# Rotation's sum moved to GpSimd, a norm and a rounding moved to ScalarE, and the start of retention begun inside the core stage

## The diff under test

On POOL, a new `xpos_sum` makes the third step of the rotation, which `xpos` made on DVE. The third norm and the first rounding of quads 0 and 1 go from POOL to ACT (`third_norm`, `rounded_up`); POOL keeps the power factor and makes the bias that ACT's form needs, so the mean is stored negated. The first two slots' query, key and value products on PE and their rotation on DVE are placed in the core's last two rounds, and the second norm's transposes and copy of quad 0 earlier, in another part of a shared tile. DVE's residual of the last quad goes one sequence each behind slots 1 to 4, with its moments behind slot 4; POOL's factors and the bias of quad 0 go behind slots 1, 2 and 5. `magnitudes` moves by one slot.

```diff
         gate = kq[:, 0:2].rearrange("p i b s -> p i (b s)")
-        xnT2 = kq[:, 3:5]
+        xnT2 = [kq[:, 3:5, 2:4, :], kq[:, 3:5, 0:2, :]]
...
                     constant_channels(n + 1)
                 scale_values(n)
             gp.wait_ge(s["vc_ready"], 2 * B)
-            second_factor(NQ - 2)
-            y_factor(NQ - 1)
-
             def stream_bias(g):
 
                 gp.wait_ge(s["xn2_ready"], QUAD * g + QUAD)
                 quad = x[:, QUAD * g:QUAD * g + QUAD, :]
                 gp.tensor_tensor(quad, quad, o_b[:, :].unsqueeze(1).broadcast_to([128, QUAD, D]), ALU.add)\
                     .then_inc(s["xb_ready"], 1)
+
+            def xpos_sum(n):
+
+                gp.wait_ge(s["qk_t"], 2 * n + 2)
+                due(gp, s["prod_ready"], 2 * (n - 3))
+                gp.tensor_tensor(qk[:, n % QUAD], qk1[:, n % 2], qk2[:, n % 2], ALU.add).then_inc(s["qk_ready"], 1)
 
             def outer_product(n):
 
                                      values.unsqueeze(1).broadcast_to([128, XE // 2, XH, XE]), ALU.mult)\
                         .then_inc(s["outer_ready"], 1)
 
+            def third_factor(g):
+
+                quad = slice(QUAD * g, QUAD * g + QUAD)
+                gp.wait_ge(s["ln3_rstd"], g + 1)
+                gp.tensor_tensor(rstd[:, 2, quad], nwt[:, g % 2], nwt[:, 3], ALU.pow).then_inc(s["ln3_pow"], 1)
+                gp.wait_ge(s["ln3_pow"], g + 1)
+                if g < 2:
+                    gp.tensor_tensor(nmr3[:, quad], mv[:, 2, quad, 0], rstd[:, 2, quad], ALU.mult).then_inc(s["nmr3_ready"], 1)
+
             def third_norm(g):
 
-                gp.wait_ge(s["ln3_rstd"], g + 1)
-                gp.wait_ge(s["memset_done"], 3)
-                gp.tensor_tensor(rstd[:, 2, QUAD * g:QUAD * g + QUAD], nwt[:, g % 2], nwt[:, 3], ALU.pow).then_inc(s["ln3_pow"], 1)
-                gp.wait_ge(s["ln3_pow"], g + 1)
+                third_factor(g)
                 due(gp, s["xr_ready"], QUAD * (g - 1))
                 for b in range(QUAD):
                     n = QUAD * g + b
                     gp.tensor_scalar(x3[:, g % 2, b, :], x[:, n, :], mv[:, 2, n, 0:1], rstd[:, 2, n:n + 1],
-                                     ALU.subtract, ALU.mult).then_inc(s["x3_ready"], 1)
-
-            def quantised(g):
+                                     ALU.add, ALU.mult).then_inc(s["x3_ready"], 1)
+
+            def rounded_up(g):
 
                 gp.wait_ge(s["qs_ready"], g + 1)
                 gp.wait_ge(s["x3_ready"], QUAD * g + QUAD)
                     n = QUAD * g + b
                     gp.tensor_scalar(xr[:, g % 2, b, :], x3[:, g % 2, b, :], qs[:, n:n + 1], MAGIC, ALU.mult, ALU.add)\
                         .then_inc(s["xr_ready"], 1)
+
+            def quantised(g):
+
                 due(gp, s["xdT_psum"], g - 1)
                 for b in range(QUAD):
...
             gp.wait_ge(s["w1_loaded"], W1)
             for n in range(B):
                 g, b = n // QUAD, n % QUAD
+                xpos_sum(n)
                 outer_product(n)
-                if n == 0:
+                if n == 1:
+                    y_factor(NQ - 1)
+                    second_factor(NQ - 2)
+                if n == 2:
+                    stream_bias(0)
+                if n == 5:
                     second_factor(NQ - 1)
-                    stream_bias(0)
                 if b == 1 and g + 1 < NQ:
                     stream_bias(g + 1)
+                if b == 1 and g >= 2:
+                    third_factor(g - 2)
                 if b == 1 and g >= 3:
                     quantised(g - 3)
-                if b == 2 and g >= 2:
-                    third_norm(g - 2)
             quantised(1)
             third_norm(2)
+            rounded_up(2)
             quantised(2)
             for n in range(B):
                 output_scale(n)
                 if n == 0:
                     third_norm(3)
                 if n == 2:
+                    rounded_up(3)
                     quantised(3)
...
+
+            def third_norm(g):
+
+                act.wait_ge(s["nmr3_ready"], g + 1)
+                for b in range(QUAD):
+                    n = QUAD * g + b
+                    act.activation(x3[:, g % 2, b, :], x[:, n, :], ACT.Identity, scale=rstd[:, 2, n:n + 1],
+                                   bias=nmr3[:, n:n + 1]).then_inc(s["x3_ready"], 1)
+
+            def rounded_up(g):
+
+                act.wait_ge(s["qs_ready"], g + 1)
+                act.wait_ge(s["x3_ready"], QUAD * g + QUAD)
+                for b in range(QUAD):
+                    n = QUAD * g + b
+                    act.activation(xr[:, g % 2, b, :], x3[:, g % 2, b, :], ACT.Identity, scale=qs[:, n:n + 1],
+                                   bias=eps[:, 2:3]).then_inc(s["xr_ready"], 1)
...
                 if 1 <= n <= 8:
                     ternary(n - 1)
+                if n == B - 1:
+                    xn2T_copy(0)
                 if 1 <= n <= B:
                     y_squares(n - 1)
                 if 2 <= n < B + 2:
                     turned_values(n - 2)
                 if n >= 3:
                     out_kept(n - 3)
-                if 11 <= n < 11 + QUAD:
-                    xn2(n - 11)
-                if n == B - 1:
-                    act.wait_ge(s["gram_psum"], B)
-                    xn2T_copy(0)
+                if 11 <= n < 13:
+                    xn2(2 * n - 22)
+                    xn2(2 * n - 21)
                 if n >= B + 1:
                     values_kept(n - B - 1)
             for n in range(B):
                         xdT_copy(0)
                     group_log(g - 1)
                     group_factor(g - 1)
+                if b == 2 and g >= 2:
+                    third_norm(g - 2)
+                if b == 0 and g >= 3:
+                    rounded_up(g - 3)
             conv_middle(0)
             retained(NQ - 1)
+            rounded_up(1)
             conv_middle(1)
...
                     .then_inc(s["qk_t"], 1)
                 ve.tensor_tensor(qk2[:, n % 2].rearrange("p k (e r) -> p k e r", r=2), pair_swapped(bk, 0, D),
                                  xs[...].rearrange("p k (e r) -> p k e r", r=2), ALU.mult).then_inc(s["qk_t"], 1)
-                ve.wait_ge(s["qk_t"], 2 * n + 2)
-                due(ve, s["outer_ready"], 2 * (n - 3))
-                ve.tensor_tensor(qk[:, n % QUAD], qk1[:, n % 2], qk2[:, n % 2], ALU.add).then_inc(s["qk_ready"], 1)
...
-            for n in range(B + 3):
+            for n in range(B + 1):
                 if n < B:
                     weights(n)
                 if n + 1 < B:
                     rotated_channels(n + 1)
+                if n == B:
+                    xpos(0)
                 if 1 <= n <= B:
                     gated_values(n - 1)
                 if 5 <= n < B + 1:
                     first_sum(n - 5)
                     if n >= 2 * QUAD and n % QUAD == 0:
                         second_moments(n // QUAD - 2)
-                if n >= B and n < B + 2:
-                    xpos(n - B)
-                if n == B + 2:
-                    for m in range(B - QUAD, B):
-                        first_sum(m)
-                    second_moments(NQ - 1)
+                if n == B:
+                    xpos(1)
...
                 if n + 2 < B:
                     xpos(n + 2)
                 query_products(n)
+                if 1 <= n <= QUAD:
+                    first_sum(B - QUAD + n - 1)
+                if n == QUAD:
+                    second_moments(NQ - 1)
                 if b == 3 and g >= 1:
                     group_factor(g - 1)
                 if b == 0 and g >= 2:
                     second_sum(g - 2)
                     third_moments(g - 2)
-                if b == 2 and g >= 2:
+                if b == 3 and g >= 2:
                     magnitudes(g - 2)
...
             for n in range(B + 3):
+                if n == B - 1:
+                    pe.wait_ge(s["kq_ready"], 2 * B)
+                    xn2_turned(0)
                 if n < B:
                     gram(n)
                 if n + 1 < B:
                     bias_products(n + 1)
                     decay_exponents(n + 1)
-                if n == B - 1:
-                    xn2_turned(0)
                 if 1 <= n <= B:
                     weighted_values(n - 1)
-                if n == B:
+                if n == B - 1:
                     pe.wait_ge(s["wv_ready"], 1)
                     qkv(0)
+                if n == B:
                     qkv(1)
```

More of the change, by code:

```diff
@@ L133, in bass_decoder_block @@
         nw2 = sb("nw2", [128, B])
+        nmr3 = sb("nmr3", [128, 2 * QUAD])
         eps = sb("eps", [128, 7])
@@ L194, in bass_decoder_block @@
             ln2_var ln3_pow ln3_rstd ln_mv ln_stats ln_std mb_ready mb_t memset_done nm_ready
[L195 to L202, removed]
+            nmr3_ready nmr_ready nwx_set o_kept o_psum outer_ready pad_set part_ready pr_abs
```

(15 more changed lines are left out.)

## The program it belongs to

```python
x = x + attn(layernorm(x))                      # selective state-space core with rotary phases, gate, RMS norm
x = x + xattn(layernorm(x), context, context)   # retention, 16 heads of 8
x = x + ffn(layernorm(x))                       # quantised w1, depthwise conv, silu, quantised w2

# in xattn: q and k are turned by xPos
q, k = xpos(q), xpos(k)            # x * cos_s + rot(x) * sin_s
sim = einsum('bhnd,bhsd->bhns', q, k) * decay_mask
ret = einsum('bhns,bhsd->bhnd', sim, v)         # then group norm, gate, out_w, out_b

# in ffn, ahead of each product
scale = 127 / clip(max(abs(x), -1), 1e-5)
xq = clip(round(x * scale), -128, 127) / scale
```

## Baseline

| | |
|---|---|
| time, median of 3 runs | 287.34 us (286.46 to 287.44) |
| the profiled execution's own time | 287.98 us |
| its span | 286.2 us |
| DVE busy | 241.2 us (84%) |
| PE busy | 221.0 us (77%) |
| POOL busy | 173.3 us (61%) |
| ScalarE (ACT) busy | 156.0 us (55%) |
| granted TensorE clock, share of full speed | 0.935 |

### One profiled run, no edit

One profiled execution on the slowest core, in us unless ns is written; L12 is line 12 of the kernel. 1 busy time (PEld: TensorE's weight loads), 2 busy tenths in 40 slices (PEclk: granted clock), 3 DMA queues, 4 the chain that ended last, 5 costly groups with the idle time before them and its releaser, 6 DMA issues.

```text
span 286.2 us, 4584 instructions
## 1 busy us (share of the span) xinstructions
PE 221.0 (77%) x1291; PEld 157.6 (55%) x1299; DVE 241.2 (84%) x598; ACT 156.0 (55%) x373; POOL 173.3 (61%) x232
## 2 busy tenths in 40 slices
PE   0587158998999999999749998699868668587562
PEld 0444054555999998988416654565645234254351
DVE  4488899998777999998868999989996897888953
ACT  1278646876355633544331436073138987679764
POOL 7040006997887888894699757389988259701110
PEclk9999867999999999999979999799979999689867
DMA  7581000000000000000000000000000000010011
GB/s 199 154 227 38 0 2 0 0 2 2 0 2 1 2 0 1 2 0 13 19 9 15 16 18 18 0 11 0 1 0 0 2 0 0 2 34 25 18 37 39
DMA packets 10864, 6.53 MB, mean 23 GB/s; under 512 B 2236, under 2 KB 10198, under 8 KB 10840
## 3 DMA queue, kind: packets, MB, share of 16 engines
q1 hardware_dynamic: 10840, 6.24, 7.8%
HBM read 5.19 MB, written 1.05 MB: 22 GB/s over the span
## 4 chain that ended last, share of the span: by engine, by line
PE 38%; DVE 34%; issue 14%; ACT 5%; POOL 5%; SPq 2%; DMA 1%; DVEq 0%; POOLq 0%; ACTq 0%
PE bank L1252 5%; PE bank L1265 5%; DVE zv L1020 5%; PE bank L1224 5%; PE bank L1165 3%; DVE bcn L886 2%; PE bank L1322 2%; PE bank L1331 2%; PE bank L1234 2%; DVE rotT L1078 2%; DVE hm L1087 2%; DVE zv L1026 1%; DVE zv L913 1%; DVE pjunk L891 1%; DMA nwx<-in_nw_row_dram 1%
## 5 line engine op out<-in xcount | busy, mean ns | idle before, releaser
L404 POOL TENSOR_TENSOR zv<-zv 128x512 f32<-128x512 f32 x32 | 38.6, 1228 | 10.7 <-DVE zv L917 10.6
L1322 PE MATMUL bank<-zv,upper 128*128 128x512 f32 x64 | 31.9, 621 | 5.3 <-POOL zv L404 5.3
L334 POOL TENSOR_TENSOR kq<-rotT,hb_col 64x1024 f32<-64x1024 f32 x16 | 30.4, 1902 | 4.4 <-DVE dcoef L960 1.8
L1020 DVE TENSOR_TENSOR zv<-bank,zv 128x512 f32<-128x512 f32 x32 | 20.7, 682 | 5.1 <-PE bank L1322 5.0
L1331 PEld LDWEIGHTS bank<-ident,zv 128*128 128x128 f32 x128 | 18.0, 209 | 11.8 <-DVE zv L1026 8.0
L945 DVE TENSOR_TENSOR kq<-bank,rotT 64x512 f32<-64x512 f32 x32 | 22.0, 686 | 1.9 <-PE bank L1224 1.4
L557 ACT ACTIVATE dec<-bank 128x512 f32<-128x512 f32 x16 | 9.6, 597 | 25.1 <-PE bank L1236 25.1
L609 ACT ACTIVATE zv<-bank 128x128 f32<-128x128 f32 x16 | 4.4, 275 | 33.1 <-issue 18.9
L441 POOL TENSOR_SCALAR hdq<-hm,wsc 128x1 f32<-128x1 f32 x16 | 4.6, 290 | 28.7 <-DVE hm L1090 28.7
L315 POOL TENSOR_TENSOR rt<-bcn,feat 128x128 f32<-128x128 f32 x16 | 7.5, 471 | 23.6 <-DVE dotq L891 23.6
L1331 PE MATMUL bank<-ident,zv 128*128 128x128 f32 x128 | 19.0, 296 | 3.4 <-DVE zv L1026 3.4
(11 more groups left out here) (249 smaller groups left out, 671.0 us busy)
## 6 DMA issues: line engine op xcount, KB each, us to landing
x<-in_x_dram SPq DMA_DIRECT2D x4, 256.0 KB, 3.7
hbs_row<-in_ctxT_dram SPq DMA_DIRECT2D x16, 64.0 KB, 1.9
out_dram<-xo SPq DMA_DIRECT2D x8, 128.0 KB, 1.8
w<-in_w_dram SPq DMA_DIRECT2D x2, 256.0 KB, 3.0
hb_row<-in_hb_row_dram SPq DMA_DIRECT2D x1, 260.0 KB
hbs_row<-in_hbs_row_dram SPq DMA_DIRECT2D x1, 260.0 KB
w_big<-in_w_big_dram SPq DMA_DIRECT2D x1, 256.0 KB
w_q<-in_w_q_dram SPq DMA_DIRECT2D x1, 256.0 KB, 2.9
```

What stands on the lines that cost most here:

```text
L334: gp.tensor_tensor(kq[rows, :, n % 2, :].rearrange("p (k h) s -> p k h s", k=2), rotT[rows, :, n, :].unsqueeze(2).broadcast_to([D - 2 * RO ...
L404: gp.tensor_tensor(outer[:, n % 2, half_, :].rearrange("p r (h e) -> p r h e", e=XE), keys[:, half_].unsqueeze(3).broadcast_to([128, XE // ...
L1020: ve.tensor_tensor(prod[:, half_, :].rearrange("p r (h e) -> p r h e", e=XE), bank[4 + 2 * (n % 2) + i][:, :].rearrange("p (r h e) -> p r ...
L1322: pe.matmul(bank[4 + 2 * (n % 2) + i][:, :], upper[:, :], half_.rearrange("p r d -> p (r d)"), start=True, stop=True).then_inc(s["csum_psu ...
```

## Timing with the edit

Change in run time: +1.7%.

The changed kernel takes 293.12 us (median; 289.14 to 294.03) where the kernel before takes 286.9 us beside it: 1.0171 times as long, 95% interval 1.0119 to 1.0223. It is slower. The median takes in all four executions; the ratio leaves out one of them (294.03 us), which ran in a slower state of the chip, so the two do not agree to the last digit. The profiled execution took 292.83 us, with a span of 291.0 us. Slots are counted from 0 here, as in the code.

A forecast was written before the change was run, and what follows sets the result against it. The prediction took DVE and POOL together, one waiting for the other, to bound the handover and retention's slots. Head 4 us plus slots 5 us minus 1 us for late roundings gave 8 us, so 279.3 us, between 273.5 and 286.

The forecast's parts named there:

- The head start: Handover from core to retention: first outer product some 5 us earlier, second slot's products some 8 us earlier.
- 4 us remain: Head: what is left of the gain after spread residuals, their moments and factors come back inside slots 1 to 5.
- each plain slot is about 0.35 us shorter: Retention's slots: DVE loses the rotation sum, 0.51 us each; 0.35 us counted for each of 14 slots, 5 us.
- the two terms together: Head and slots of retention: 4 us remaining from the earlier start and 5 us from shorter slots.
- the head's term: Handover to retention: about 4 us remain after the spread work returns in slots 1 to 5.
- The step that failed: POOL's part of a retention slot: 2.27 + 0.6 + about 0.55 is 3.4 us, below 4.02; third norm's move counted nothing.
- The strongest way to the other side: Slots and handover: POOL limits, DVE's sums stretch, TensorE stalls; 4.2 us slots, about 289 us; slower by over 0.5%: 0.13.
- The sum on POOL is worth 5 us by itself: Retention's slots: rotation sum moved from DVE to POOL, 0.35 us for each of 14 slots, 5 us.
- The tail keeps its length: Feed-forward tail after retention: should keep its length.
- 1 us may come back: Late roundings on ScalarE may take back 1 us of the gain.

## Afterwards

### Why the prediction was wrong

Forecast were 279.3 us, between 273.5 and 286; measured were 293.1 us. The main cause of the measured outcome: the change put POOL's small power factors of the norms in front of the outer products that the next slot needs. POOL works its list in order, so it stood still at three of them, for 2.2, 5.7 and 5.4 us, until DVE had ended its slot. PE then idled and DVE waited up to 6.5 us. With only these factors placed one slot later and all else of the change kept, the kernel took 279.5 us instead of 293.1 us; that shows it. The length of a wait does not tell its cost. With the third norm's two factors moved (waits of 5.7 and 5.4 us), next to nothing was gained up to slot 13 (DVE starts it at 208.76 instead of 208.72) and 6.4 us at slot 14; moving the second norm's factor too (2.2 us) brought 4.9 us more (284.5 to 279.5 us). The cost also hangs on the sum: with the rotation's sum back on DVE, the factors cost some 2 us only (289.9 us early, 287.9 us late; 1.0099 and 1.0026 times the time before).

Point by point:

- *The head start, slot 1's products 8 us earlier:* they came 6.6 us earlier (142.70 instead of 149.33). Right in mechanism, 1.4 us too large. The first outer product, which was to be 5 us earlier, was so by 1.8 us (136.26 instead of 138.05), as it then waited for ScalarE's copy of the values.
- *Of that, 4 us remain, and each plain slot is about 0.35 us shorter, 5 us in all:* in the changed kernel the stretch from slot 1 to slot 15 took 81.2 us instead of 69.8. With the three factors later it took 68.4 us, which is close to what the two terms together ask for (69.8 + 4 of returned work - 5, so 68.8 us). That they agree there is luck in part, for two errors cancel. With the factors later and the sum on DVE, the stretch took 76.8 us where the head's term alone asks for 73.8, and the sum's move then brought 8.4 us where 5 were counted. For the kernel as changed they did not hold at all. POOL's part of a slot was sized too small, at 0.6 us for the sum; it took 0.84 us on average.
- *The step that failed:* POOL's slot was added up from busy times, 2.27 + 0.6 + 0.55 = 3.4 us, found to be below the 4.02 us of a slot, and of the rest it said "this mostly keeps POOL from becoming the limit, and I count nothing". POOL's waiting was put at nothing without a reason. What the runs showed in its place: three waits of 13.3 us in all, busy for only 59.8 of 81.9 us, and 12 to 14 us of the kernel's time (293.1 against 279.5 us by the medians, 1.0171 against 0.9738 by the ratios). The order of POOL's list was part of the diff, and it was read as a place for work (power factors "come back inside slots 1 to 5"), never as a place for waits. The question not asked of each moved factor: when does its input exist, and what stands behind it? The diff moves the third norm's factor by one slot to the front, and DVE's moments did not move with it, and it puts the second norm's last factor only one slot behind its moments, which is too early for an engine that runs ahead of DVE.
- *The strongest way to the other side, about 289 us with POOL as the limit:* the right engine and the right direction, but by another road. It was to be POOL's load and its blocking of DVE's sums. With the sum taken off POOL again, the changed kernel still took 289.9 us, slower than before; and with the sum on it POOL was busy for under 60 of 82 us in the slots. That its number lies near the measured time is luck.
- *The sum on POOL is worth 5 us by itself:* its worth hangs on the rest. Alone in the kernel before, it gave nothing (289.5 us, 1.0048 times the time before, interval 0.9999 to 1.0096), since POOL was then busy for 68.2 of 70.3 us. With third norm and first rounding of two quads off POOL and the waits moved, putting the sum back on DVE took the kernel from 279.5 to 287.9 us. So the room for the sum seems to come from moving the norm and the rounding, which was counted as nothing; this is read from POOL's busy time (68.2 us alone, 60.8 us with all the change and the factors later), as the norm was not moved by itself.
- *The tail keeps its length, 1 us may come back:* it kept it to a tenth (67.1 us in both).

The rounding of quad 0 (3.2 us), which stood between the factor and slot 14's outer product, did not hold DVE up by itself: with the factor moved it still stood ahead of that outer product, was made in time, and DVE went through slot 14 without a wait. What stays open: why the wait of 2.2 us cost so much, as it is followed by several waits of DVE (2.6, 0.9 and 2.0 us) that were not taken apart; and what the head start or the move of the norm is worth alone, which no run tried. PE's lower clock behind an idle stretch is read from the rows (3.56 instead of 1.88 us for four products) and was not tried by itself.

### What to carry to other kernels

When work is moved on an engine that runs ahead of the others, ask of every instruction not only how long it takes but when its inputs exist: three instructions of one microsecond on 128x4 elements, each one slot too early, cost 12 to 14 us together here, though the longest of their waits cost next to nothing. Look for where the next engine stands still, not for the longest wait. Put an instruction that depends on the slow engine's newest result behind the one that the slow engine needs next. And where parts of a change each look worthless alone, test them together before they are dropped: here the sum on POOL gave nothing by itself and 8 us with the rest in place.

### What the runs showed of the hardware that was not expected

DVE's adding of halves, of two on-chip tiles of 512 elements each, was slowed by POOL in both kernels (1.27 us on average before and 1.00 us after, 0.69 us alone), and POOL's sum is slowed in turn. In the changed kernel, POOL's timeline has the same sum at two lengths; DVE's adding of halves in that time stands below:

```profile
153.80 0.77 POOL L397 TENSOR_TENSOR zv<-zv 128x256 f32<-128x256 f32 x1
154.64 2.28 POOL L408 TENSOR_TENSOR zv<-zv 128x512 f32<-128x512 f32 x2
156.88 1.18 POOL L397 TENSOR_TENSOR zv<-zv 128x256 f32<-128x256 f32 x1
```

```profile
156.19 1.28 DVE L1063 TENSOR_TENSOR zv<-zv 128x512 f32<-128x512 f32 x1
```

DVE began its adding of halves at 156.19, met the end of POOL's outer product (156.92), and ended 0.55 us behind it, at 157.47; POOL's sum, begun at 156.88, took 1.18 us instead of 0.77 and ended 0.59 us behind that. The page SBUF — State Buffer of the Trainium skill (Who interferes with whom) states that the two share one port pair and that it is an exclusive lock; these rows agree. DVE's products, which read one operand from PE's banks, took 0.67 to 0.69 us in all 32 cases of the changed kernel, whatever POOL did. POOL's power of 128x4 elements took 1.02 us and its product of as many 0.20 us (at 208.22 and 209.31 in the changed kernel), so here the function and not the size made the difference.
